# Softmax division before the turn back, and identity transposes on TensorE, in a two-layer decoder

**Trace summary.** One profiled execution on the slowest core, in us unless ns is written; L12 is line 12 of the kernel. 1 busy time (PEld: TensorE's weight loads), 2 busy tenths in 40 slices (PEclk: granted clock), 3 DMA queues, 4 the chain that ended last, 5 costly groups with the idle time before them and its releaser, 6 DMA issues. The chain is left out here.

```text
span 1258.9 us, 20831 instructions
## 1 busy us (share of the span) xinstructions
PE 1154.1 (92%) x7306; PEld 835.9 (66%) x7306; DVE 601.0 (48%) x2148; ACT 511.5 (41%) x1297; POOL 194.5 (15%) x261
## 2 busy tenths in 40 slices
PE   7999999999999999987799999995688999999986
PEld 6777777777777777674555655663455666667765
DVE  3254646555454646553511111113566666676531
ACT  4345545353445445324122222221254545554641
POOL 0101121211211211310100000003322132321010
PEclk9999999999999999999799999998688999999999
DMA  6202011020202011035311111112111333233222
GB/s 214 76 1 76 14 32 66 26 76 26 76 18 76 27 59 43 18 120 191 114 40 51 42 47 45 44 46 65 46 48 35 98 111 110 61 99 98 76 89 88
DMA packets 56056, 84.60 MB, mean 67 GB/s; under 512 B 9619, under 2 KB 38675, under 8 KB 54803
## 3 DMA queue, kind: packets, MB, share of 16 engines
q1 hardware_dynamic: 52882, 74.87, 18.4%
q0 software_dynamic: 3072, 8.39, 2.1%
HBM read 62.69 MB, written 20.55 MB: 66 GB/s over the span
## 5 line engine op out<-in xcount | busy, mean ns | idle before, releaser
L1085 PE MATMUL bank<-s_w,s_tT 128*128 x312 | 142.1, 599 | 0.6 <-ACT s_tT L979 0.6
L1006 ACT ACTIVATE s_w<-bank,s_mcol 128x256 f32<-128x256 f32 x256 | 96.9, 489 | 52.0 <-PE bank L1085 51.6
L1972 DVE CUSTOM_DVE_ANT_0 s_w<-bank,s_ki 128x256 f32<-128x256 f32 x256 | 90.6, 419 | 18.8 <-PE bank L1085 18.7
L1085 PEld LDWEIGHTS bank<-s_w,s_tT 128*128 128x128 f32 x312 | 56.9, 193 | 57.9 <-issue 57.9
L837 ACT ACTIVATE s_probs<-bank,s_nmax 128x256 f32<-128x256 f32 x128 | 59.4, 470 | 83.1 <-DVE s_nmax L1794 83.1
L1085 PE MATMUL bank<-s_xT,s_wq 128*128 128x256 f32 x336 | 83.9, 392 | 5.9 <-DMA s_xT<-in_cT 2.6
L1085 PEld LDWEIGHTS bank<-s_xT,s_wq 128*128 128x128 f32 x336 | 62.3, 195 | 17.4 <-issue 3.6
L1085 PE MATMUL bank<-s_probsT,s_V 128*128 128x256 f32 x256 | 68.5, 391 | 2.5 <-ACT s_probsT L909 1.4
L1085 PE MATMUL bank<-s_KT,s_QT 128*128 128x256 f32 x256 | 66.6, 384 | 1.1 <-ACT s_probs L837 1.1
L1794 DVE TENSOR_REDUCE s_nmax<-bank 128x2 f32<-128x512 f32 x64 | 44.1, 689 | 42.3 <-PE bank L1085 41.7
L1085 PE MATMUL bank<-s_wo,s_OT 128*128 128x256 f32 x256 | 60.4, 385 | 0.7 <-ACT s_OT L913 0.7
(11 more groups left out here) (298 smaller groups left out, 2339.5 us busy)
## 6 DMA issues: line engine op xcount, KB each, us to landing
s_w<-in_w SPq DMA_DIRECT2D x24, 512.0 KB, 5.6
s_x<-rows_by_expert SPq DMA_DIRECT2D x39, 128.0 KB, 2.0
expert_out<-s_nT SPq DMA_DIRECT2D x39, 128.0 KB, 1.7
s_QT<-in_W SPq DMA_DIRECT2D x16, 256.0 KB, 3.3
s_OT<-in_W SPq DMA_DIRECT2D x4, 1024.0 KB, 6.2
s_w<-in_W SPq DMA_DIRECT2D x16, 256.0 KB, 3.1
s_w<-in_W SPq DMA_DIRECT2D x4, 1024.0 KB, 6.4
s_cT<-in_cT SPq DMA_DIRECT2D x14, 256.0 KB, 3.0
```

Of the source, the lines that this page charges most:

```text
L1006: ins = a.activation(ring1[4 * (Q % 2) + g][:, t, :], hs_ps[g][:, t, :], ACT.Exp, bias=mcol[:, c, t:t + 1])
L1085: return pe.matmul(o, l, rh, start=(k == 0), stop=(k == n - 1))
L1972: ins = v.tensor_tensor_reduce(junk[g][:, t, :], hs_ps[g][:, t, :], mask1[:], -1.0, BIG, ALU.add, ALU.min, nmp[Q % 2][:, t, 32 * g + spare ...
```

**Old kernel.**

| stretch, us | TensorE busy, us | VectorE busy, us | ScalarE busy, us | granted clock |
|---|---|---|---|---|
| whole profiled execution (1260.69, span 1258.9) | 1154.1 (92%) | 601.0 (48%) | 511.5 (41%) | 0.96 |
| 0 to 560, first layer | 528.72 | 295.54 | 257.47 | 1.00 |
| 650 to 865, experts | 213.01 | 41.33 | 54.04 | 1.00 |
| 865 to 900, second layer begins | 15.34 | 18.26 | 3.47 | 0.59 |
| 1055 to 1215, second layer | 154.29 | 100.02 | 86.70 | 0.98 |

**Computes.**

```python
# layer 0: 8-head attention with shared K, V; masked cross attention; then
h = x + _attention(_rmsnorm(x, ln1_w), wq, wk, wv, wo)     # 16 heads of 16
h = h + _moe(_rmsnorm(h, ln2_w), gate_w, w1, w2, w3)       # top 2 of 8 experts
# where _attention ends with
probs = jax.nn.softmax(scores, axis=-1)
out = jnp.einsum('bhqk,bkhd->bqhd', probs, v).reshape(B, S, H)
return out @ wo.T
# layer 1: a scan along the tokens and a projection, then cross attention on ctx_1024
attn = jax.nn.softmax(energy / np.sqrt(D), axis=3)         # 16 heads of 16
out = jnp.einsum('nhqk,nkhd->nqhd', attn, v).reshape(N, L, E)
return out @ Wo + bo
# then a feed-forward of the one expert chosen for each sequence
```

**Modification.** The values are laid out as value, ones, value: the 16 columns of an even head, 16 columns of ones, and the 16 of the odd head. A quad of even heads then leaves its output in rows 0 to 15 of each strip and sixteen copies of its sum in rows 16 to 31; a quad of odd heads leaves them the other way round. ScalarE stores the even quad twice, each copy with half of the rows scaled to zero. VectorE combines them with the odd quad into one tile of outputs and one of sums, swaps the halves of each strip of the sums, takes reciprocals and multiplies. The product is already in the layout that the projection reads, so `turn_back`, the tile `On` in this role and its turn (`OMT`, `O1T`) are gone. The stored values of the second layer grow from 288 to 384 columns per 128 tokens.

Apart from that, TensorE runs transposes of the identity, whose results nobody reads, at a few places: some in the last bodies of the first layer, 26 after the plan, 40 ahead of the second layer's bodies, and some in the first two of these.

```diff
-VW = HD + 1
-VP = HM * VW + HD
+VP = 3 * HD * (HM // 2)
...
-            def copy_sums(H, Q):
+            def part_out(H, Q):
+
                 H.W.full(a, Q, SUMS)
-                H.W.copy(a.activation(H.OTq[:, Q % 2, :], H.W.ps(SUMS)[:, 0, :], ACT.Copy), SUMS)
+                if Q // 2 >= len(H.part):
+                    H.W.out(a, Q - 2 * len(H.part) + 1, SUMS)
+                to = H.part_of(Q)
+                a.activation(to[:, 0, :], H.W.ps(SUMS)[:, 0, :], ACT.Copy, scale=even[:, 0:1]).then_inc(part_ok, 1)
+                H.W.copy(a.activation(to[:, 1, :], H.W.ps(SUMS)[:, 0, :], ACT.Copy, scale=odd[:, 0:1]), SUMS)
...
-                        hd = 8 * (Q % NQ // 2) + 2 * g + Q % 2
-                        ins = mm(H.W.ps(SUMS)[32 * g:32 * g + 32, 0, :], H.V[Q // NQ % 2][:, m, hd * VW:hd * VW + 32],
+                        c0 = 3 * HD * (4 * (Q % NQ // 2) + g) + HD * (Q % 2)
+                        ins = mm(H.W.ps(SUMS)[32 * g:32 * g + 32, 0, :], H.V[Q // NQ % 2][:, m, c0:c0 + 32],
                                  H.ring[4 * (Q % 2) + g][:, m, :], m, T2)
                 H.W.fill(ins, SUMS)
-
-            def turn_back(H, Q):
-
-                H.W.out(pe, Q, SUMS)
-                H.W.free(pe, Q, BACK)
-                for t in range(T2):
-                    ins = pe.transpose(H.W.ps(BACK)[:, t, 0:P], H.OTq[:, Q % 2, t * P:(t + 1) * P], ident[:])
-                H.W.fill(ins, BACK)
...
+            def awake(bk, n):
+
+                for _ in range(n):
+                    pe.transpose(bk[:, 0, 0:P], ident[:], ident[:])
+
+            def awake_in(W, c, i, n):
+
+                W.free(pe, c, i)
+                awake(W.ps(i), n)
...
                     if route and i == 1:
-
-                        WA.out(pe, 4 * (b - 2) + 3, BACK)
-                        turn(FA, b - 2, OMT, On)
-                    if route and i == 2:
-                        FA.out(pe, b - 2, OMT)
+                        pe.wait_ge(o_ok, HA.pair(4 * (b - 2) + 3) + 1)
                         lin(FA, b - 2, PROJ, nT, wom)
...
                     if b == B and i == 5:
                         ahead(1)
+                        awake_in(FA, b - 2, N2T, 4)
...
+                    if b == B:
+                        awake_in(WA, q + 2, SUMS, 4)
                     weighted(HA, q + 2)
...
+                if b == B:
+                    awake_in(WA, q + 3, SUMS, 4)
                 if heads:
                     weighted(HA, q + 3)
...
             WA.out(pe, 0, AHEAD + 13)
+            pe.wait_ge(plan, 11)
+            awake(bank[0], 26)
...
                 before()
+                if 0 <= Q < 8:
+                    if Q > 0:
+                        HC.W.out(pe, Q - 1, TURN)
+                    awake_in(WC, Q, TURN, 4)
                 if quad(Q - 1):
                     scoreT(HC, Q - 1, tops)
                 if quad(Q):
                     turn_max(HC, Q)
-                if quad(Q - 2):
-                    turn_back(HC, Q - 2)
                 after()
...
+                    if -1 <= b < 1:
+                        awake_in(FC, b + 1, SSM, 10)
                     if has(b + 1):
                         pe.wait_ge(scan_ok, b + 2)
                         lin(FC, b + 1, SSM, yT, wout)
...
                     if has(b - 1):
-                        FC.out(pe, b - 1, O1T)
-                        lin(FC, b - 1, PROJ1, oT, wo1)
+                        pe.wait_ge(o_ok, HC.pair(4 * b - 1) + 1)
+                        lin(FC, b - 1, PROJ1, oT1[(b - 1) % 2], wo1)
...
                     if has(b + 1):
+                        if -1 <= b < 1:
+                            awake_in(FC, b + 1, X4T, 12)
                         pe.wait_ge(x4_ok, b + 2)
                         turn(FC, b + 1, X4T, x4)
...
             lin(FC, 0, V1, cT, wv1)
+            pe.wait_ge(gi, 1)
+            awake(bank[0], 14)
+            pe.wait_ge(yk_in[0], 32)
+            awake(bank[0], 12)
+            pe.wait_ge(comb, 1)
+            awake(bank[0], 14)
             for b in BODIES:
                 body(b)
...
-            def head_out(H, Q):
-
-                H.W.full(v, Q, BACK)
-                sums = H.W.ps(BACK)[:, :, 0:P].rearrange("p t (g n) -> p t g n", n=32)
-                v.reciprocal(rrq[:], sums[:, :, :, HD]).then_inc(inv_m, 1)
-                v.wait_ge(inv_m, H.before + Q + 1)
-                j, e = Q % NQ // 2, Q % 2
-                for t in range(T2):
-                    o = On[:, t, P * j:P * j + P].rearrange("p (g two n) -> p g two n", two=2, n=HD)[:, :, e, :]
-                    ins = v.tensor_tensor(o, sums[:, t, :, 0:HD], rrq[:, t, :].unsqueeze(2).broadcast_to([P, 4, HD]), ALU.mult)
-                H.W.copy(ins, BACK)
+            def pair_out(H, Q):
+
+                n, part, o = H.pair(Q), H.part_of(Q), H.oT_of(Q)[:, Q % NQ // 2, :]
+                H.W.full(v, Q, SUMS)
+                H.W.out(v, Q - 1, SUMS)
+                ps = H.W.ps(SUMS)[:, 0, :]
+                need(v, o_ok, n)
+                v.scalar_tensor_tensor(H.sums, ps, even[:, 0:1], part[:, 1, :], ALU.mult, ALU.add).then_inc(swapped, 1)
+                H.W.copy(v.scalar_tensor_tensor(o, ps, odd[:, 0:1], part[:, 0, :], ALU.mult, ALU.add), SUMS)
+                v.wait_ge(swapped, 2 * n + 1)
+                v.stream_shuffle(H.sums, H.sums, [HD + k for k in range(HD)] + list(range(HD))).then_inc(swapped, 1)
+                v.wait_ge(swapped, 2 * n + 2)
+                v.reciprocal(H.sums, H.sums).then_inc(inv_m, 1)
+                v.wait_ge(inv_m, n + 1)
+                H.W.out(v, Q, SUMS)
+                v.tensor_tensor(o, o, H.sums, ALU.mult).then_inc(o_ok, 1)
...
-                    head_out(HA, q + 1)
-                    head_out(HA, q + 2)
+                    pair_out(HA, q + 1)
```

More of the change, by code:

```diff
@@ L143, in build, with by_head @@
         KTo = act_tile("KTo")
-        VmP = sb("VmP", [P, T2, HM * VW + HD])
-        Vmh = VmP[:, :, 0:HM * VW].rearrange("p t (h w) -> p t h w", w=VW)
+        VmP = sb("VmP", [P, T2, VP])
+        def by_head(v):
+            return v.rearrange("p t (h b n) -> p t h b n", b=3, n=HD)
+        Vmh = by_head(VmP[:])
         nmp = [sb("nmp_e", [P, T2, P])[:], sb("nmp_o", [P, T2, P])[:]]
@@ L155, in build @@
         rrx = sb("rrx", [P, T2])
-        rrq = sb("rrq", [P, T2, NQ])
         W1s = QT[:].rearrange("p h n -> p (h n)").rearrange("p (t f) -> p t f", t=D2)
@@ L166, in build @@
         VL = [w1[:, 4 + i].rearrange("p t n -> p (t n)")[:, 0:T2 * VP].rearrange("p (t n) -> p t n", t=T2) for i in range(2)]
-        def by_head(v):
-            return v[:, :, 0:HM * VW].rearrange("p t (h w) -> p t h w", w=VW)
         Vh = by_head(VL[0])
@@ L173, in build @@
         QA = [probs[2][:, 0, :], probs[2][:, 1, :]]
-        OTq0, OTq1 = nT, w3[:, 0, :, 0:S]
-        oT = w3[:, 1, :, 0:S]
+        part0, part1 = [On[:]], [w3[:, 0, :, 0:S], w3[:, 6, :, 0:S]]
+        oT0, oT1 = [nT[:]], [w3[:, 1, :, 0:S], w3[:, 5, :, 0:S]]
+        sums0, sums1 = sb("sums0", [P, S]), w3[:, 7, 0, 0:S]
         r5 = w3[:, 2, :, 0:S]
@@ L180, in build @@
         b1s = sb("b1s", [P, FT1])
-        b2s = sb("b2s", [P, D])
+        b2s = KT
         hF = wo0[:].rearrange("p h n -> p (h n)").rearrange("p (f n) -> p f n", n=S)
@@ L246, in build @@
         Kst = [k.rearrange("p (j n) -> p j n", j=2) for k in k_at]
-        zero = spare0[:, 2 * S + 2 * T2 * VP:2 * S + 2 * T2 * VP + D]
+        zero = spare1[:, T2 * VP + 4 * S:T2 * VP + 4 * S + D]
         kv_src = [xT, cT, x]
@@ L255, in build @@
         yf = sb("yf", [P, B * T2 * 2])
-        ymul = sb("ymul", [P, B * T2, 2, E])
+        ymul = V[:].rearrange("p t n -> p (t n)").rearrange("p (a k e) -> p a k e", k=2, e=E)
         xg = [x[:, 0, :], x[:, 1, :]]
@@ L302, in build @@
         m_exp = sem("m_exp")
+        part_ok = sem("part_ok")
+        swapped = sem("swapped")
+        o_ok = sem("o_ok")
         l1_const = sem("l1_const")
@@ L306, in build @@
         x_inv = sem("x_inv")
-        v_ones = sem("v_ones")
         x1_ok = sem("x1_ok")
@@ L427, in n @@
                 return self.at[c, i]
-        TURN, SUMS, BACK = 0, 1, 3
+        TURN, SUMS = 0, 1
         AV = 10
-        (ATT, P0, P1, P2, P3, X1T, P4, CTXW, XSC, OMT, PROJ, XTU, XATT, N2T, LOGIT, N1T, QM, KM, RANK) = range(10, 29)
+        (ATT, P0, P1, P2, P3, X1T, P4, CTXW, XSC, PROJ, XTU, XATT, N2T, LOGIT, N1T, QM, KM, RANK) = range(10, 28)
         VM = 30
@@ L442, in fills0 @@
                 q = 4 * (b - 1)
-                if has(b - 2):
-                    w.append((q - 1, BACK))
                 if has(b):
@@ L452, in fills0 @@
                     w.append((b - 1, VM))
-                for c, i in ((b - 1, XSC), (b - 2, OMT), (b - 2, PROJ), (b - 1, XTU), (b - 1, XATT), (b - 2, N2T),
+                for c, i in ((b - 1, XSC), (b - 2, PROJ), (b - 1, XTU), (b - 1, XATT), (b - 2, N2T),
                              (b - 2, LOGIT), (b - 1, N1T), (b - 1, QM), (b - 1, KM), (b - 2, RANK),
@@ L461, in fills0 @@
```

(97 more changed lines are left out.)

**Outcome.** Run time went up by 2.8%.

After the change the median of three runs was 1297.80 us (1291.41 to 1298.50), against 1260.62 us before. The ratio is 1.0282, with a 95% interval of 1.0243 to 1.0322.

The account below looks back on a forecast made before the run. TensorE was taken to bound the kernel where the heads are computed. The terms -17 (removed transposes), -3 (shorter way to the projection), -9 (clock) and +4 (identity transposes) gave -25 us: 1236 us, range 1221 to 1250.

Parts of the forecast that it names:

- The size of the chain on VectorE: On VectorE, 64 reciprocals and 128 products give way to 32 chains of five wide operations, an estimated 2 us each.
- Mostly off the path: VectorE gets more work from the 32 new chains, but mostly where TensorE does not wait; no cost in the sum.
- The clock behind each wait: TensorE's clock was taken to fall only where the second layer starts, averaging 0.90 over 155 us; holding it gains 9 us.
- The removed transposes: In both layers, 192 transposes fewer on TensorE, some 25 us; some return as waits for VectorE, so 17 us gained.
- the shorter way to the projection: Ahead of the projection, a chain of transpose, eviction, transpose, eviction goes away: 3 us gained.
- The identity transposes: About 150 on TensorE, 20 us, mostly before existing waits: 4 us on the path, 9 us gained by holding the clock.
- The rival that the prediction named: VectorE's maxima delayed, TensorE waiting 0.8 us more in 32 pairs, identity transposes costing 20 us: some 1272 us; slower given 0.05.

**Why the prediction was wrong.**

The prediction was 1236 us with a range of 1221 to 1250 us; measured were 1297.80 us, 61.8 us more. Two of its steps failed: the size of the new chain on VectorE, which 42.2 us of that hang on, and the claim that this chain is mostly off the path, which stays wrong even with a chain of the size that was forecast.

The main cause is the reciprocal of 128x256 sums on VectorE. It takes 1753 ns, there are 32 of them, and half stand in the second layer ahead of work that TensorE waits for. With a product of 294 ns in its place (which leaves the inversion out), and everything else of the change kept, the kernel took 1255.64 us: 42.2 us less. In the profiled executions 12.4 us of the difference had come by the first turn of the experts' rows, and 31.5 us lie in the second layer.

- **The size of the chain on VectorE: wrong, and the largest part of the error.** The prediction gave the five wide operations (two that combine, a shuffle, a reciprocal, a product) an estimated 2 us, about what they take with a product in the reciprocal's place (1.9 us). The chain occupies 3.40 us, 1.75 of them the reciprocal. A hint stood in the profile of before: the reciprocal took 157 ns for 2 columns and 200 ns for 8, the latter out of PSUM, and nothing there had measured a wide one. Between 2 and 256 columns it grows by (1753 - 157) / 254 = 6.3 ns a column, an estimate from these two widths. The Trainium skill, "VectorE: DVE Perf Modes", section "First, the fixed hardware budget", says that the reciprocal is an iterative divide with a repeat count of 8 in VectorE's pipe. The measured 1753 ns, six times the 294 ns of a product with a constant, fit an operation that repeats for each element; no run shows the repeats themselves. The change turned 64 reciprocals of 8 columns, 12.8 us, into 32 of 256, 56.1 us.

- **"Mostly off the path": wrong.** With the short product the chain had about the size that was forecast, and the kernel still took 1255.64 us, a ratio to before of 0.9979 (0.9961 to 0.9998), where the forecast was 25 us faster. VectorE is 52% busy over the whole span, but it works in a fixed order. In each body of the second layer one chain stands right ahead of the sum and norm of the next sequence's rows, the other ahead of the sum that feeds the next norm and of the maxima behind it. The first delay arrives undiminished: the chain grew from 0.50 to 3.40 us and TensorE's wait from 0.95 to 3.84 us. Moving shuffle, reciprocal and product of that one chain behind the next maxima, which left VectorE's work the same, took TensorE's wait down to 1.23 us and the kernel from 1297.80 to 1277.03 us.

- **The clock behind each wait: missing from the sum, and of the other sign.** The forecast had the clock rise, and had it low only where the second layer starts. Before the change it was also 0.81 from 600 to 650 us, and 0.96 in the late bodies. A late body took 6.84 us more: 2.89 in the wait for the normed rows, 1.2 in waits for the maxima, about 1.5 less by twelve transposes of an estimated 0.13 us each, and 4.2 that remain. The mean granted clock in it fell from 0.96 to 0.89, so 10.5 instead of 3.3 us ran at half speed (1.2 instead of 2.4 GHz). That is an estimated 3.6 us of lost work at most, which would be most of that rest. In this body the lower clock starts at the end of the wait of 3.84 us, and again about 2.5 us after the one of 1.05 us. The Trainium skill, "TensorE: Matmul & The Clock Gate", section "Why this matters for your kernels", advises against idle gaps between bursts of matmuls, so that throughput does not drop; the wait of 3.84 us, with four transposes behind it in 1.12 us instead of 0.66, agrees. The length of one wait does not settle it: in the kernel before, two waits of 0.95 and 1.02 us were followed by one stretch at the lower clock, and with only the identity transposes added the same two waits were followed by none.

- **The removed transposes, forecast as 17 us gained plus 3 for the shorter way to the projection: right in the first layer only while the reciprocal is short.** With the short product the turn before the last router logits came 15.2 us earlier than in the kernel before (593.50 against 608.70 us), more than half of what was forecast for both layers. With the reciprocal it came 2.6 us earlier (606.09), since TensorE then waited 11.2 us in seven bodies, and 3.6 us at the last, for the product that the projection reads. With the short product 0.2 us are left of the 11.2, and the last is 2.15 us. In the second layer even with the short chain nothing comes back: 393.5 us against 382.6.

- **The identity transposes, forecast as 9 us gained and 4 paid: about right in sum for the kernel before, and nothing in the changed one.** Put alone into the kernel before they gave 1255.48 us, a ratio of 0.9969 (0.9947 to 0.9990), 3.7 us less than the 1259.22 us of the kernel before in the same series. How much was gained and how much paid, no run separates. Taken out of the changed kernel they left 1292.79 us, with a ratio to before (1.0269) that is not told apart from that of the whole change (1.0282).

- **The rival that the prediction named had half of the mechanism, and too small a price.** It had VectorE's maxima delayed by 0.8 us in each pair, and the identity transposes costing their full 20 us and holding no clock, and came to 1272 us. Its sum counts only 6 us for those 20; with 20 it would have been about 1287 us, still too low. The identity transposes cost nothing clear of noise, as said above. The delay was right: in the second layer one pair of each body costs 2.89 us by the norm, the other 1.2 us by the maxima, and the clock comes on top.

That a delay on VectorE alone costs time in this way shows in the kernel before with only 16 reciprocals of 1742 ns added, whose results nobody reads, at these places of the second layer: 1276.32 us, 15.5 us more than the kernel before in the same series (1260.80 us), with a wait for the normed rows of 2.59 us against 0.95, a body of 44.14 us and a clock of 0.92. The loss is smaller than that of the change, where 3.40 us instead of 2.2 stand ahead of that sum.

What is left open: whether what is left of the chain makes up the whole 10.9 us by which the second layer stays longer with the short product; why the second layer's late bodies ran at a full clock when identity transposes stood only in its first ones; and how much of the 4.2 us rest in a body is the clock. No run was made for any of the three.

**What to carry to other kernels.**

Fewer and wider instructions are not always cheaper: find out from a trace what the operation costs for each column before it is spread over copies of the same value. Sixteen copies of each sum were inverted here to save two transposes for every four heads. An engine that is half idle can still set the pace when it works in order, so look at what stands right behind the new work in its queue, move it behind that, and count the clock that TensorE loses in each new gap.

**What the runs showed of the hardware.**

- On VectorE a reciprocal of 128x256 in float32 takes 1753 ns from SBUF to SBUF; a product with a constant of that shape takes 294 ns, a product of two tiles 425, a shuffle inside the strips of 32 partitions 437.
- A wait of TensorE can cost more than its length. With 1.46 us less VectorE work at each of two places of a body TensorE's waits in it fell by 2.7 us (from 3.84 to 2.38, and from 1.2 to nothing), and the body was 4.33 us shorter, with a clock of 0.92 against 0.89.
- TensorE's clock can differ where instructions and waits are the same: late bodies with the same work took 39.44 us at a clock of 1.00 and 41.06 us at 0.96, in two kernels that differ only in identity transposes more than 100 us earlier.
- With transposes of the identity put into waits the granted clock was higher there and behind them: 0.93 from 900 to 950 us, against 0.81 without them.
